# An RG-LRU mixer and a routed attention layer on 8 cores: the mixer's halves in f16, h in buffers of its own, x of the first unit added by TensorE, and another order of the steps

## What was changed

The halves of x, h and the mixer's weights become f16 (`xh`, `xl`, `wr`), the weights scaled by 2^8, and the scale is taken out again in the activation of the gate, in the factor of the input and in `x1_add`. h has buffers `hh`, `hl` of its own, so `h_split` no longer waits for the input projection. For chunks 0 and 1 (`SUMMED = 2`) TensorE adds x into the bank of `x1_sum` by matmuls of x's halves with a scaled identity; `x1_add` then only takes the statistics from the bank, `ln_apply` reads the bank, and the steps `load_x 0` and `load_x 1` are gone. The list of steps is another, with the same steps otherwise.

```diff
--- before.py
+++ after.py
@@ -55,6 +55,8 @@
 WARM_UP = 16
 KEEP_WARM = 4
 
+SUMMED = 2
+
 POOL_SPLITS = (1, 2)
 
 
@@ -67,165 +69,167 @@
 
 
 STEPS = """
-x_split 0 0 | keep_warm 0 | gate 0 0 | w_prep 1 | x_load 0 | load_w 1 | gate 0 1 | load_w 0 | inp 0 0 | x_split 0 1 | w_prep 0 |
-    load_bo | biases | bo_split | tanh 0 0 | x_split 1 0 | scan_in 0 0 | inp 0 1 | scan 0 0 | tanh 0 1 | x_split 1 1 |
-    scan_in 0 1 | h_split 0 0 | scan 0 1 | w_prep 2 | h_split 0 1 | gate 1 0 | tanh 1 0 | x_split 2 0 | inp 1 0 | sim_square |
-    x_split 2 1 | scan_in 1 0 | x1_add 0 0 | gate 1 1 | x1_sum 0 0 | ln 0 | sim_sum | load_bias | scan_in 1 1 | scan 1 0 |
-    tanh 1 1 | ln_apply 0 | x_load 1 | w_low 0 0 | w_high 0 0 | inp 1 1 | sim_norm 0 | keep_warm 1 | x1_turn 0 0 | sim_norm 1 |
-    scan 1 1 | sim_norm 2 | x1_turn 0 1 | inp 2 0 | load_w 2 | load_gates | sim_norm 3 | gate 2 0 | gates_tanh | logits 0 |
-    h_split 1 0 | gate 2 1 | sim_norm 4 | norm_root 0 | h_split 1 1 | x1_sum 1 0 | load_sim | route_mask 0 | w_high 1 0 |
-    tanh 2 0 | w_low 1 0 | x_load 2 | mask_turn 0 | tanh 2 1 | x1_add 1 0 | spread 0 | mask 0 0 | spread 1 | load_x 0 |
-    spread 2 | mask 0 1 | ln 1 | spread 3 | scan_in 2 0 | inp 2 1
+w_prep 1 | x_split 0 0 | gate 0 0 | gate 0 1 | x_split 0 1 | keep_warm 0 | load_w 1 | load_bo | inp 0 0 | bo_split | w_prep 0 |
+    scan_in 0 0 | inp 0 1 | gate 1 0 | scan_in 0 1 | gate 1 1 | biases | scan 0 0 | x_load 0 | tanh 0 0 | inp 1 0 | scan 0 1 |
+    x_split 1 0 | tanh 0 1 | x_split 1 1 | load_w 0 | w_prep 2 | h_split 0 0 | x1_sum 0 0 | tanh 1 0 | load_bias | sim_square |
+    h_split 0 1 | x_split 2 0 | scan_in 1 0 | x_load 1 | scan 1 0 | tanh 1 1 | x_split 2 1 | inp 1 1 | w_high 0 0 | x1_add 0 0 |
+    ln 0 | sim_sum | scan_in 1 1 | w_low 0 0 | ln_apply 0 | w_low 1 0 | load_w 2 | load_gates | sim_norm 0 | scan 1 1 |
+    x_load 2 | w_high 1 0 | load_sim | gate 2 0 | sim_norm 1 | gate 2 1 | x1_turn 0 0 | sim_norm 2 | x1_turn 0 1 |
+    load_qkv 0 0 | sim_norm 3 | h_split 1 0 | load_qkv 1 0 | load_qkv 2 0 | inp 2 0 | gates_tanh | logits 0 | sim_norm 4 |
+    keep_warm 1 | x1_sum 1 0 | w_high 2 0 | norm_root 0 | h_split 1 1 | tanh 2 0 | route_mask 0 | w_low 2 0 | w_high 0 1 |
+    mask_turn 0 | x1_add 1 0 | scan_in 2 0 | tanh 2 1 | spread 0 | spread 1 | mask 0 0 | scan 2 0 | spread 2 | spread 3 | ln 1 |
+    inp 2 1
 qkv 0 0 1
-qkv 0 0 0 | mask 0 2 | x_split 3 0 | ln_apply 1 | load_x 1 | load_qkv 0 0 | w_high 2 0 | scan_in 2 1 | mask 0 3 | x_split 3 1 |
-    w_low 2 0
-qkv 0 1 1 | load_qkv 1 0
-qkv 0 1 0 | x1_turn 1 0 | x1_turn 1 1
-qkv 0 2 1 | inp 3 0 | scan 2 0 | gate 3 0 | load_qkv 2 0
-qkv 0 3 1 | scan 2 1 | w_high 0 1 | h_split 2 0 | norm_root 1
-qkv 0 0 2 | x_load 3 | load_qkv 0 1
-qkv 0 2 0
-qkv 0 1 2 | h_split 2 1 | load_qkv 1 1 | load_o | w_low 0 1 | logits 1 | x1_sum 2 0 | load_x 2 | load_x 3 | load_qkv 2 1 |
-    mask 0 4 | route_mask 1 | gate 3 1 | x1_sum 2 1
-qkv 0 2 2 | x1_add 2 0
-qkv 0 3 0 | x1_add 2 1 | mask_turn 1 | w_high 1 1
-qkv 0 3 2
-qkv 0 4 0
-qkv 0 5 0
-qkv 0 6 0 | inp 3 1
-qkv 0 4 1 | mask 0 5
-qkv 0 5 1 | ln 2 | tanh 3 0
+qkv 0 0 0
+qkv 0 1 0 | mask 0 1 | scan_in 2 1
+qkv 0 1 1 | h_split 2 0
+qkv 0 0 2 | load_qkv 0 1
+qkv 0 1 2 | mask 0 2
+qkv 0 2 0 | ln_apply 1 | mask 0 3 | scan 2 1 | x_split 3 0 | x_load 3 | x1_turn 1 0 | h_split 2 1 | mask 0 4 | load_x 2
+qkv 0 3 0 | x1_turn 1 1
+qkv 0 2 2
+qkv 0 2 1 | x1_sum 2 0 | logits 1 | gate 3 0
+qkv 0 3 2 | x_split 3 1 | norm_root 1 | w_high 1 1 | x1_sum 2 1 | load_qkv 1 1 | load_qkv 2 1 | w_low 0 1 | route_mask 1 |
+    x1_add 2 0 | x1_add 2 1 | gate 3 1 | tanh 3 0 | inp 3 0 | mask_turn 1 | mask_load 1 0
...
@@ -303,6 +307,8 @@
         early = {"gate": (6, 7), "inp": (3, 5), "x1_sum": (4, 0), "x1_turn": (6, 7)}
         later = {"gate": (6, 6), "inp": (3, 3), "x1_sum": (6, 3), "x1_turn": (6, 3)}
         bank = (early if c < 3 else later)[name][n]
+        if name == "x1_sum" and c < SUMMED:
+            signal, reads = "x1_ready", 2
         if c in (0, 2) and name in ("gate", "inp"):
             bank = {"gate": (0, 1), "inp": (2, 3) if c == 0 else (3, 6)}[name][n]
         elif c == 2 and name == "x1_sum":
@@ -396,9 +402,10 @@
 
         ident = sb("ident", [P, P], f32)
         identb = sb("identb", [P, P], bf16)
+        ident_up = sb("ident_up", [P, P], f16)
         causal = sb("causal", [P, P], bf16)
         earlier = sb("earlier", [P, E, E], f32)
-        wr = sb("wr", [P, 2, 3, KC, C], f32r)
+        wr = sb("wr", [P, 2, 3, KC, C], f16)
         wqkv = sb("wqkv", [P, 2, 3, E, KC, D], f16)
         wo_e = sb("wo_e", [P, 2, E * C], f16)
         sn = sb("sn", [P, KC, 2 * E], f16)
@@ -408,13 +415,17 @@
         gate_sb = sb("gate_sb", [P, 3, E], f32)
         bias_ig = sb("bias_ig", [P, 2, KC], f32)
         bias_gh = sb("bias_gh", [P, KC], f32)
+        bias_up = sb("bias_up", [P, KC], f32)
         bo_rows = sb("bo_rows", [P, C + P], f16)
         roots = sb("roots", [P, E + UT], f32)
-        epsilons = sb("epsilons", [P, UT], f32)
+        half_down = sb("half_down", [P, 1], f32)
+        epsilons = sb("epsilons", [P, 2, UT], f32)
         channels = sb("channels", [P, UT], f32)
 
-        xh = sb("xh", [P, 2, KC, HT], f32r)
-        xl = sb("xl", [P, 2, KC, HT], f32r)
+        xh = sb("xh", [P, 2, KC, HT], f16)
+        xl = sb("xl", [P, 2, KC, HT], f16)
+        hh = sb("hh", [P, 2, KC, HT], f16)
+        hl = sb("hl", [P, 2, KC, HT], f16)
         x_late = sb("x_late", [P, KC, HT], f32)
         gbuf = sb("gbuf", [P, KC, HT], f32)
         vbuf = sb("vbuf", [P, HT], f32)
@@ -709,16 +720,24 @@
                 u, at, _ = chunk(c)
                 bank_ready(pe, ("x1_sum", c, g))
                 if (c, g) == (0, 0):
-                    pe.wait_ge(sem("cleared"), 11)
+                    pe.wait_ge(sem("cleared"), 13)
                     pe.wait_ge(sem("bo_split"), 2)
-                pe.matmul(bank_of("x1_sum", c, g), lhsT=downs, rhs=bo_pair.unsqueeze(1).to_broadcast([2, 2, C]), start=True, stop=False)
+                pe.matmul(bank_of("x1_sum", c, g), lhsT=units, rhs=bo_pair.unsqueeze(1).to_broadcast([2, 2, C]), start=True, stop=False)
+                if c < SUMMED:
+                    pe.wait_ge(sem("ident_up"), 1)
+                    for t in range(2):
+                        tok = slice(at.start + (2 * g + t) * P, at.start + (2 * g + t + 1) * P)
+                        for k in range(KC):
+                            for xs in (xh, xl):
+                                pe.matmul(bank_of("x1_sum", c, g)[:, t * C + k * P:t * C + (k + 1) * P], lhsT=xs[:, u % 2, k, tok],
+                                          rhs=ident_up[:, :], start=False, stop=False)
                 wait(pe, "hl_ready", KC * (c + 1))
                 if c == 0:
                     pe.wait_ge(sem("out_w_split"), 1)
                 for t in range(2):
                     tok = slice(at.start + (2 * g + t) * P, at.start + (2 * g + t + 1) * P)
                     pairs = [(xs, w) for k in range(KC) for w, xs in split(
-                        lambda s: wr[:, s, OUT_W, k, :], lambda s: (xh, xl)[s][:, u % 2, k, tok])]
+                        lambda s: wr[:, s, OUT_W, k, :], lambda s: (hh, hl)[s][:, u % 2, k, tok])]
                     r = passes(bank_of("x1_sum", c, g)[:, t * C:(t + 1) * C], pairs, first=False, last=t == 1)
                 r.then_inc(full_signal("x1_sum", c, g), 1)
 
@@ -859,12 +878,13 @@
             def w_prep(n):
                 act.wait_ge(sem(f"w_loaded{n}"), 16)
                 act.activation(wr[:, 0, n, :, :].rearrange("p k c -> p (k c)"), w_raw[:, n, :, :].rearrange("p k c -> p (k c)"),
-                               ACT.Copy).then_inc(sem("w_high"), 1)
+                               ACT.Copy, scale=UP).then_inc(sem("w_high"), 1)
 
             def biases():
 
                 act.wait_ge(sem("bias_loaded"), 16)
                 act.activation(bias_gh[:, :], bias_ig[:, 1, :], ACT.Copy, scale=0.5).then_inc(sem("bias_halved"), 1)
+                act.activation(bias_up[:, :], bias_ig[:, 0, :], ACT.Copy, scale=UP).then_inc(sem("bias_halved"), 1)
 
             def gates_tanh():
                 bank_read(act, "sim_sum")
@@ -887,35 +907,37 @@
             def x_split(c, k):
                 u, tok, _ = chunk(c)
                 act.wait_ge(sem(f"xt_loaded{c}"), 32)
-                if u >= 2:
-
-                    bank_full(act, *X1_SUMS[u - 2])
+                if u == 2:
+                    bank_full(act, *X1_SUMS[0])
+                elif u > 2:
+                    bank_full(act, "inp", c - 2, 1)
                 act.activation(xh[:, u % 2, k, tok], x_raw(u)[:, k, tok], ACT.Copy).then_inc(sem("xh_ready"), 1)
 
             def tanh(c, m):
                 u, tok, _ = chunk(c)
                 if c == 0:
-                    act.wait_ge(sem("bias_halved"), 1)
+                    act.wait_ge(sem("bias_halved"), 2)
 
                 wait(act, "scanned", KC * (c - 1) + m + 1 if u else 0)
```

(118 more changed lines are left out.)

122 lines of the change are left out of this document (59 added, 63 removed).

## The computation

```python
x = layernorm(x + rg_lru(x, Wi, bi, Wg, bg, Wo, bo))      # x: 16 x 1024 x 256, f32
x = layernorm(x + moe_attention(x, sim, gates, q, k, v, o))

def rg_lru(x, ...):
    u = x @ Wi.T + bi
    g = sigmoid(x @ Wg.T + bg)
    h_t = g_t * h_(t-1) + (1 - g_t) * u_t                  # scan over the 1024 tokens
    return h @ Wo.T + bo

def moe_attention(x, ...):
    logits = norm(x) @ norm(sim) - sigmoid(gates)
    mask = logits > 0  (the top 2 where none is), routing = softmax over the masked
    q, k, v = sum over the 8 experts of mask_e * x @ proj_e   # 256 -> 128
    attn = causal_softmax(q k^T / sqrt(128)) v
    return sum over e of mask_e * routing_e * attn @ o_e      # 128 -> 256
```

## The kernel as it stood

| | |
|---|---|
| time, median of 3 runs | 261.96 us |
| time of the profiled execution | 262.85 us |
| its span, slowest core | 261.1 us (cores 257.5 to 261.1) |
| TensorE matmuls, busy | 247.6 us (95%), 1657 matmuls |
| VectorE busy | 206.3 us (79%) |
| ScalarE, GpSimd busy | 113.4 us (43%), 69.6 us (27%) |
| DMA, mean over the span | 22.11 MB, 85 GB/s |
| granted TensorE clock of the core | 0.988 |

### Profiler output for the unedited kernel

One profiled execution on the slowest core, in us unless ns is written; L12 is line 12 of the kernel. 1 busy time (PEld: TensorE's weight loads), 2 busy tenths in 40 slices (PEclk: granted clock), 3 DMA queues, 4 the chain that ended last, 5 costly groups with the idle time before them and its releaser, 6 DMA issues.

```text
span 261.1 us, 4747 instructions; the slowest of 8 cores (257.5 to 261.1 us)
## 1 busy us (share of the span) xinstructions
PE 247.6 (95%) x1657; PEld 159.1 (61%) x1657; DVE 206.3 (79%) x478; ACT 113.4 (43%) x247; POOL 69.6 (27%) x111
## 2 busy tenths in 40 slices
...
DVE  3689999999899995468978997399985654966784
...
GB/s 109 225 234 169 236 277 3 3 148 88 11 161 3 30 115 159 1 120 0 4 90 61 104 97 86 110 4 11 60 35 78 83 0 0 123 90 95 80 0 80
DMA packets 45149, 22.11 MB, mean 85 GB/s; under 512 B 29252, under 2 KB 42822, under 8 KB 45126
## 3 DMA queue, kind: packets, MB, share of 16 engines
...
## 4 chain that ended last, share of the span: by engine, by line
PE 66%; DVE 12%; DMA 7%; issue 6%; ACT 3%; POOL 3%; SPq 1%; POOLq 0%; DVEq 0%; ACTq 0%
PE banks L664 65%; DMA p<-w_mixer 3%; DMA mk<-mask_rows 2%; POOL side L1440 2%; DMA v<-vs 2%; DVE xm L1285 1%; DVE x L1350 1%; PE banks L714 1%; DMA mask_rows<-maskt 1%; DVE wqkv L1090 1%; DVE x L1358 1%; POOL rs L1450 1%; DVE st L1146 1%; DVE ps L1309 1%; ACT x L1025 1%
## 5 line engine op out<-in xcount | busy, mean ns | idle before, releaser
L664 PE MATMUL banks<-xm,wqkv 128*128 128x256 f16 (+1 forms) x864 | 134.3, 309 | 0.7 <-DVE xm L1285 0.7
L664 PEld LDWEIGHTS banks<-xm,wqkv 128*128 128x128 f16 x864 | 83.3, 98 | 45.4 <-issue 2.9
L1440 POOL TENSOR_TENSOR side<-side,tmp 128x256 f32<-128x256 f32 x48 | 38.2, 796 | 105.7 <-ACT tmp L1017 102.9
L664 PE MATMUL banks<-wo_e,a 128*128 128x512 f16 x192 | 47.7, 379 | 0.0
L1285 DVE TENSOR_TENSOR xm<-x1t,mk 128x2048 f16<-128x2048 f16 (+1 forms) x40 | 40.0, 1012 | 3.8 <-DMA mk<-mask_rows 3.8
L1350 DVE SCALAR_TENSOR_TENSOR x<-banks,cw,x 128x256 f32<-128x256 f32 x64 | 30.8, 481 | 6.5 <-PE banks L664 4.6
L1017 ACT ACTIVATE tmp<-banks,cw 128x256 f32<-128x256 f32 x48 | 20.6, 468 | 19.7 <-issue 17.0
L664 PEld LDWEIGHTS banks<-wo_e,a 128*128 128x128 f16 x192 | 18.1, 98 | 16.4 <-issue 0.6
L664 PE MATMUL banks<-xh,wr 128*128 128x512 f32 (+1 forms) x80 | 22.7, 370 | 0.6 <-POOL xl L1413 0.6
L967 ACT ACTIVATE p<-banks,negmax 128x128 f32<-128x128 f32 (+7 forms) x16 | 11.8, 738 | 22.4 <-DVE negmax L1302 21.2
L1420 POOL TENSOR_TENSOR vp<-mv,epsilons 128x4 f32<-128x4 f32 (+1 forms) x5 | 1.4, 278 | 70.0 <-DVE mv L1157 70.0
...
## 6 DMA issues: line engine op xcount, KB each, us to landing
...
```

The costliest lines, as they stand in the source:

```text
L664: r = pe.matmul(dst, lhsT=w, rhs=m, start=first and n == 0, stop=last and n == len(pairs) - 1)
L1440: pool.tensor_tensor(side[:, j % 2, :], side[:, j % 2, :], tmp[:, n % TMP_RING, :], ALU.add).then_inc(sem("side_added"), 1)
```

## A guess before measuring

TensorE was taken to bound the kernel from 40 to 240 us, VectorE's feed and the loads sharing the bound from 20 to 40. 262.0 - 3.4 (TensorE) - 1.4 (VectorE and loads) = 257.2 us, range 253.0 to 262.0.

## On the chip

New time over old: 1.0029, so close to no change.

The changed kernel takes 262.85 us (median of 20 runs, 261.00 to 264.03) against 261.91 us before: the ratio is 1.0029, 95% interval 1.0015 to 1.0042. It is slower by 0.3%, where 257.2 us and a gain of 1.8% had been forecast. Two of the 20 runs of the kernel before were in a slower state of the chip (291.7 and 293.0 us), and the ratios leave such runs out. The profiled execution of the changed kernel took 261.92 us, with a span of 260.2 us.

What follows compares the result with a forecast made beforehand.

Steps and rivals of the forecast that it cites:

- What the f16 halves save on TensorE: TensorE's matmuls: twelve projections save 2.0 us, eight output sums 2.6, matmuls adding x cost 1.2; net minus 3.4 us.
- That a shortened matmul shortens the kernel: From 40 to 240 us TensorE is busy almost without a gap, so every matmul shortened there shortens the kernel.
- What VectorE saves: VectorE, full from 20 to 40 us, loses two additions of 0.68 us, 1.4 us; its splits take as long.
- the new order counted as a help: 20 to 40 us: with less loading and separate h buffers, may close some of TensorE's 1.8 us idle; 1.4 with VectorE.
- The way to a slower end that was named: TensorE waits for masks or x1 where VectorE is full, losing some 3 us more than the halves save; about 265 us.

## Looking back

### Why the prediction was wrong

**The main cause.** The new order of steps moves the 1 MB load of o_proj from about 21 us to 51.7 us, 4.6 us ahead of the DMA transposes of x1 on which TensorE's next logits depend. The transposes land 4.6 us after issue instead of 2.4; TensorE, which ran there without a gap, waits 0 to 1.8 us, longer on a core where the load itself landed later (7.6 to 10.4 us after its issue); and on one core the granted clock fell to 0.66 for 5 us after the wait, which cost it 1.7 us more. The time is that of the slowest core. With that one step put back to its early place and nothing else changed, the kernel took 260.64 us, 0.9923 of the kernel before (0.9894 to 0.9952), where the changed kernel took 1.0029: the place of the load costs 2.8 us, give or take 0.8, and turns a gain into a small loss. With the load moved late in the old order (and ScalarE's split of it, which needs it), the new code went from 0.9966 to 1.0127. The cause was moved in both directions and the time followed.

**What the f16 halves save on TensorE.** Forecast were 3.4 us: six wide matmuls from 1.51 to 1.34 us, an output sum from 1.92 to 1.60, less 1.2 us for the matmuls that add x. Measured were 1.30 us, 1.64 us and 0.9 us, and 4.0 us of busy time in all (246.1 to 242.1, mean of the cores). This step held, and saved 0.6 us of work more than forecast.

**That a shortened matmul shortens the kernel.** The prediction took every us of matmul saved between 40 and 240 us as a us of the kernel. It held only in part. With the new code in the old order the time fell by 1.1 us, not by 3 or more: TensorE idles 5.1 us instead of 4.5 up to 60 us, where VectorE is all but full, and then meets a wait of up to 1.4 us for the transposed probabilities. That a TensorE which is ahead reaches transfers that did not come earlier fits this, but no run shows it by itself.

**What VectorE saves.** Forecast was 1.4 us, two additions of 0.68 us. With the new code in the old order VectorE's busy time fell by 1.4 us (206.1 to 204.7, mean of the cores), but in the changed kernel by 0.4 only (205.7): the four normalisations of the last chunk take 777 ns each in the new order and 505 in the old, 1.1 us together, for a reason that is not shown. And in neither did it become time: TensorE's idle time up to 60 us went up and not down.

**The step that failed: the new order counted as a help.** The prediction had the smaller loads, h's own buffers and the new order close some of the 1.8 us that TensorE idled from 20 to 40 us, and booked 1.4 us for VectorE and the loads together. In fact that idle time grew, from 1.7 to 2.6 us (mean of the cores), and up to 60 us it is 6.6 us, 4.5 before; behind 60 us the wait for x1's transposes adds 0.9 us in the mean and up to 3.4 us on one core with its lower clock. A wait for a DMA behind 60 us was no term of the sum, and nothing in it asked where each load now stands in SyncE's queue. With the new order on the old code the time was 266.28 us, 4.6 us above the kernel before; on the new code the order costs 1.7 us by the ratios. It is the place of the one load that makes the order a loss there: with it early the ratio is 0.9923, against 0.9966 for the new code in the old order. The new list of steps has `load_o` behind a mask load of chunk 1 and shortly ahead of the turn of x1, where the old one has it among the first weight loads, and that could have been read.

**The way to a slower end that was named.** It was a wait for masks or x1 where VectorE is full, at 265 us. The wait that came was for x1, but for its transposes in the DMA queue at 61 to 65 us and not for VectorE. Making one weight split later brought the first qkv matmul 0.9 us forward and gave the time back as a 1.1 us wait for masked x; the time stayed (262.96 us). The first 60 us are full of VectorE's work, and this move within them gained nothing.

**What stays open.** With the load early the kernel is 2.0 us faster than before, not 4.8. About 2 us of the difference are TensorE's larger idle time up to 60 us. Order and code both add to it (mean of the cores): 4.5 us in the kernel before, 5.1 with the new code alone, 5.7 with the new order alone, 6.6 with both. One wait of 1.3 to 1.4 us, for `sn`, the normalised `sim`, from VectorE, is on every core of both these kernels in the new order and on none in the old; which step has to move to remove it was not tried. Nor is every fall of the clock due to the load of o_proj: the changed kernel's core 0 has 0.79 from 16 to 24 us, and three cores still show 0.91 from 20 to 40 us with the load early.
